# Routing products placed later, one copy dropped, and one constant product ahead of each pair of scores

### What does this kernel compute?

```python
# x, ctx: (32, 64, 256); 8 heads; 16 experts, top 4
def xattn(q, k, v, gamma):                  # heads over channels, 8 channels each
    qh, kh, vh = (a.reshape(B, 8, 8, 256) for a in (q, k, v))
    qk = einsum('bhdq,bhdl->bhql', qh, kh) / sqrt(8)
    return gamma * einsum('bhql,bhdl->bhdq', softmax(qk), vh).reshape(B, 64, 256)

def ffn(h):                                 # h: 2048 rows of 256
    logits = h @ router_weight.T + router_bias
    top_val, top_idx = top_k(logits, 4)
    scores = scatter(softmax(top_val), top_idx)
    gate, up = split(h @ gate_up_proj[e] + gate_up_bias[e])      # even, odd columns
    gate, up = min(gate, 7), clip(up, -7, 7)
    y = ((up + 1) * gate * sigmoid(1.702 * gate)) @ down_proj[e] + down_bias[e]
    return sum_e scores[:, e] * y

x = x + tanh(g_xattn) * xattn(layernorm(x), ctx, ctx, gamma)
x = x + tanh(g_ffn) * ffn(layernorm(x))
```

### What was edited?

The top values are written by the max instruction into their final place, and the copy into it goes. The logits product moves from `at` 12 to 13, the ranks product from `at` 4 to 6, and the three VectorE instructions behind the ranks from `at` 5, 6, 7 to 7, 8, 9. From the second step on, a bf16 product of two constants (`identb` as weights, `ones` as 256 moving columns) is written into the S1 bank just freed, ahead of the scores, which overwrite it.

```diff
-        best = sb("best", [P, 8], F32)
...
                     if at == 15:
                         dve.wait_ge(S["route_link"], done + 1)
-                        nc.vector.max(best[:], lg[:]).then_inc(S["route_link"], 1)
+                        nc.vector.max(top[:, u], lg[:]).then_inc(S["route_link"], 1)
...
                         dve.wait_ge(S["route_link"], done + 2)
-                        nc.vector.tensor_copy(top[:, bass.ds(u, 1)], best[:].unsqueeze(1))
-                        nc.vector.max_index(tidx[:], best[:], lg[:]).then_inc(S["route_link"], 1)
+                        nc.vector.max_index(tidx[:], top[:, u], lg[:]).then_inc(S["route_link"], 1)
...
-                    if at == 5:
+                    if at == 7:
                         dve.wait_ge(S["ranks"], u + 1)
                         nc.vector.tensor_tensor(slot_base[:], RB[:, E:2 * E], e_region, ALU.add).then_inc(S["route_link"], 1)
-                    if at == 6:
+                    if at == 8:
...
-                    if at == 7:
+                    if at == 9:
...
                         if g >= 2:
                             pe.wait_ge(S["max_ready"], g - 1)
+                        if t >= 1:
+                            nc.tensor.matmul(S1[g % 2][:, 0:L], identb[:], ones[:].unsqueeze(1).to_broadcast([P, 2, P]), start=True, stop=True)
...
-                    if at == 4 and s.on(5):
+                    if at == 6 and s.on(5):
...
-                    if at == 12 and s.on(4):
+                    if at == 13 and s.on(4):
```

### Where does the old version spend its time?

The page is one execution under the profiler, slowest core; times in us unless marked ns, Lnnn a source line. Parts: engine busy times, 40 slices in busy tenths (PEclk is TensorE's granted clock), DMA queues, the critical chain, the costliest instruction groups (busy, mean ns, idle before and its releaser), DMA issues.

```text
span 603.7 us, 13208 instructions
## 1 busy us (share of the span) xinstructions
PE 471.4 (78%) x3188; PEld 227.6 (38%) x3189; DVE 477.5 (79%) x1294; ACT 270.0 (45%) x626; POOL 240.7 (40%) x334
## 2 busy tenths in 40 slices
PE   0658778888887888888338999999999999999400
PEld 0112223223222222331213666666666656666300
DVE  4767889989999989954464788887888778887488
ACT  2117777767777767765103333333333333333100
POOL 7522235665666664454450323333333233333300
PEclk9999999979999979995559999999999999999955
DMA  3297455665656665564622222222222222221099
GB/s 106 61 295 227 143 184 182 188 195 163 193 188 189 183 190 172 182 214 134 223 104 66 92 86 85 83 83 69 89 86 76 79 89 81 90 90 44 16 353 328
DMA packets 84460, 86.05 MB, mean 143 GB/s; under 512 B 11178, under 2 KB 74689, under 8 KB 84417
## 3 DMA queue, kind: packets, MB, share of 16 engines
q1 hardware_dynamic: 76464, 67.95, 38.0%
q0 software_dynamic: 6864, 17.32, 7.9%
q10 hardware_dynamic: 1088, 0.26, 0.2%
HBM read 46.68 MB, written 27.93 MB: 124 GB/s over the span
## 4 chain that ended last, share of the span: by engine, by line
PE 52%; DVE 25%; DMA 7%; issue 5%; SPq 5%; ACT 3%; POOL 3%; ACTq 1%; DVEq 0%; POOLq 0%
PE bank L998 21%; DVE mx L706 11%; PE bank L1017 10%; PE bank L875 7%; PE bank L885 6%; DVE xs L847 4%; SPq L299 3%; PE bank L1008 3%; PE bank L1027 3%; DVE work L756 3%; ACT work L553 1%; DMA area<-in_ctx 1%; DMA yd<-work,idxc 1%; DMA work<-att_raw 1%; PE bank L966 1%
## 5 line engine op out<-in xcount | busy, mean ns | idle before, releaser
L706 DVE TENSOR_REDUCE mx<-bank 128x2 f32<-128x512 f32 x256 | 170.8, 678 | 15.2 <-PE bank L892 13.6
L553 ACT ACTIVATE work<-bank 128x512 f32<-128x512 f32 x256 | 150.5, 602 | 70.5 <-PE bank L885 66.5
L998 PE MATMUL bank<-wgu,work 128*128 x316 | 149.1, 594 | 2.3 <-ACT work L620 1.5
L528 POOL DMA_INDIRECT yd<-work,idxc x79 | 77.7, 984 | 177.5 <-DVE work L830 173.9
L885 PE MATMUL bank<-area 64*128 64x256 bf16 x512 | 102.9, 289 | 34.8 <-DVE mx L706 24.8
L892 PE MATMUL bank<-area 62*128 62x256 bf16 x512 | 108.1, 299 | 24.9 <-DMA area<-work 15.7
L875 PE MATMUL bank<-work 128*32 128x256 f32 x1024 | 89.1, 423 | 0.1
L1017 PE MATMUL bank<-wdn,work 128*128 x316 | 81.6, 381 | 2.0 <-ACT work L632 2.0
L885 PEld LDWEIGHTS bank<-area 64*128 64x128 bf16 x512 | 30.9, 96 | 123.5 <-ACT work L553 87.1
L620 ACT COPY work<-bank 128x256 f32<-128x256 f32 x79 | 29.4, 372 | 100.4 <-PE bank L1008 100.4
L820 DVE TENSOR_TENSOR work<-bank,area 128x512 f32<-128x512 f32 x79 | 54.7, 692 | 21.3 <-PE bank L998 18.2
(11 more groups left out here) (137 smaller groups left out, 517.2 us busy)
## 6 DMA issues: line engine op xcount, KB each, us to landing
area<-work SPq DMA_DIRECT2D x192, 64.0 KB
work<-xd SPq DMA_DIRECT2D x79, 136.0 KB, 2.1
wgu<-in_L_ffn_gate_up_proj SPq DMA_DIRECT2D x16, 512.0 KB, 4.1
area<-yd SPq DMA_DIRECT2D x16, 512.0 KB, 8.2
wdn<-in_L_ffn_down_proj SPq DMA_DIRECT2D x16, 256.0 KB, 4.6
att_raw<-area SPq DMA_DIRECT2D x16, 256.0 KB, 4.5
work<-att_raw SPq DMA_DIRECT2D x64, 64.0 KB
area<-_L_ffn_gate_up_proj_bias SPq DMA_DIRECT2D x8, 512.0 KB, 6.9
```

Source lines behind the costliest of these rows:

```text
L528: nc.gpsimd.indirect_dma_start(out=yd, out_offset=IndexOnAxis(idxc[:, slot:slot + 1], 0), in_=ysb[:, slot], in_offset=None, bounds_check=T ...
L553: nc.scalar.activation(prob[:, n % HEADS], ST[n % 2][:], ACT.Exp, scale=SCALE).then_inc(S["exp_ready"], 1)
L706: nc.vector.tensor_reduce(mx[:, t % 2, to:to + 2], S1[at % 2][:].rearrange("p (c l) -> p c l", c=2), AX.X, ALU.max).then_inc(S["max_ready" ...
L998: ins = nc.tensor.matmul(GU[slot % 2][:], xT[:, slot % 2, c * P:(c + 1) * P], wgu[:, e, c], start=(c == 0), stop=(c == HC - 1))
```

### How long did it take before?

| | |
|---|---|
| median of 3 runs | 606.87 us (603.3 to 613.63) |
| profiled execution, its own time | 605.57 us |
| its span | 603.7 us |
| mean granted TensorE clock | 0.922 |
| busy, share of span: PE, DVE, ACT, POOL | 78%, 79%, 45%, 40% |

### What was predicted before the run?

VectorE was taken to bound the attention stage. From 606.9 us, less 4.4 for the copy, plus 4 for late scores, plus 1 for early steps, less 4.5 for the clock, came 603 us, range 593 to 613.

### What happened to the run time?

The edit cost 3.8% of the run time.

The changed kernel takes 629.16 us (626.14 to 630.78, 4 runs) against 607.32 us (603.3 to 613.63, 4 runs) for the kernel before in the same comparison: ratio 1.0377, 95% interval 1.0306 to 1.0447. It is slower by 3.8%. The profiled execution took 629.61 us with a span of 627.8 us, 24.1 us more than before; its mean granted TensorE clock is 0.929. Executions of one kernel differ by some 10 us, and the one profile that is of a slow execution (616.40 us, eight products in the turns with slack) is read for step lengths only.

A forecast was written before the change was run, and what follows sets the result against it.

The forecast's parts named there:

- The pace: In the attention stage VectorE sets the pace, busy all 15.00 us; added TensorE work costs nothing until TensorE is late.
- That just fits on average: Attention stage: fifteen products, 1.5 to 3.0 us, fit 2.98 us of TensorE idle time; late scores cost 4 us in all.
- The size of one product: Each of 240 constant products of 256 columns ahead of the scores takes 0.10 to 0.20 us of TensorE.
- The early steps: In the early steps (60 to 75 us) neither engine is full; the longer turn costs about 1 us more.
- The copy: Dropping the attention stage's copy of top values gives back 0.44 us in about ten of sixteen steps, 4.4 us.
- The places moved: Moving ranks and logits frees TensorE of 0.6 and 0.4 us of waits a step, as slack, not time.
- The clock: Busier TensorE may hold its clock in the attention stage, sparing three stretches of lost VectorE time, 4.5 us.
- The rival named: Attention stage: TensorE becomes the pacing engine, 240 products cost about 0.10 us each, time about 615 us; chance 0.13.
- spared waits: In the rival's sum, waits taken off the products' 24 us together with the copy; no separate size was given.

### Why was the prediction wrong?

The prediction was 603 us, no change beyond 2%, range 593 to 613; 629.16 us were measured, 3.8% slower. **The main cause is the constant product ahead of each pair of scores**, which makes the scores, and with them VectorE's row maxima, come late: with it left out of the changed kernel the time was 609.13 us against 607.24 before (ratio 1.0009), and put alone into the kernel before it made 627.23 us (ratio 1.0299).

- **The pace.** It was said that VectorE sets the pace of the attention stage (steps of 16 pairs) and TensorE is free until it is late. Before the change VectorE was busy 15.00 of 15 us in a middle stretch. With the products it is busy 13.81 us, and the idle time in front of the row maxima rose from 14.2 to 32.1 us, 30.1 of it ended by the scores.
- **The step that failed: "That just fits on average".** Fifteen products of 0.10 to 0.20 us were laid against 2.98 us of TensorE's idle time in 15 us, with a loss of 0.1 us on a sixth of the pairs, 4 us in all. The idle time was not spread over the turns. Behind two turns of four TensorE does value products (eight matmuls with the softmax values) and came to the next scores without a pause; its waits for a maximum stood in front of scores that followed the other two, in five of those eight turns of a step. Eight products a step in the turns with slack made a step 0.48 us longer (15.13 against 14.65 us without products) and the whole kernel 610.85 us; eight in the other, tight turns made it 1.25 us longer and the kernel 622.70 us. Of the 0.48 us about 0.31 is a VectorE comparison that ran beside a GpSimd instruction (0.52 us instead of 0.21), so the products in the slack turns cost about 0.02 us each by themselves, an estimate from these steps. All sixteen make a step of 16.30 us, where most steps of the kernel before took 15.03. In the whole kernel the products cost 20.0 us (629.16 against 609.13 without them), where 4 us and 1 us for the early steps were put, less 4.5 us for the clock.
- **The size of one product.** A product was given 0.10 to 0.20 us of TensorE. The upper bound is what was measured: 0.21 us from the product's start to that of the scores. With 16 columns instead of 256 the gap was still 0.11 us and the kernel took 619.16 us, so 0.10 us is the other 240 columns and the rest is not. The Trainium skill, page "TensorE: Matmul & The Clock Gate", section "The mechanism" of Part 3, says that a weight load overlaps a running matmul only if it goes to other rows of the array; the scores use 62 or 64 rows of the array, the constant product all 128. By that rule the scores' weights could not be loaded beside it. The trace agrees there: the product is recorded from 189.66 us and the scores' first weight load from 189.87. But it also has the second weight load of the same scores, onto the same 64 rows, from 189.88 us, beside their first matmul, recorded from 189.87 for 0.28 us, where the rows differ from the page. No run here put the product on half the rows, so the cause of the 0.11 us is not shown.
- **The early steps.** They were given 1 us, and this term was too small too. The first reciprocal, which ends these steps, starts at 78.44 instead of 72.67 us, 5.8 us later, and without the products at 72.07. The early steps have no routing work, so VectorE has less to do between maxima (13.05 of 15 us), and the stretch of 60 to 75 us now shows TensorE at 13.30 us and VectorE at 10.86.
- **The copy.** It was to give 4.4 us, at 0.44 us in each of ten steps. With the copy dropped alone the kernel took 607.78 us against 607.49 (ratio 1.0032, interval 0.9994 to 1.0070), no gain. The mean of 0.44 us hid two things: 0.16 us where nothing was in its way, and up to 0.71 us where it ended together with a GpSimd instruction that had started earlier. Taken out, that wait moved to the next comparison, 0.66 us instead of 0.21. With the routing products placed later as well, and no constant products, the comparison took 0.21 us in each step up to 250 us and a step at full clock 14.65 us instead of 15.03; the clock then fell in every other step and the gain was lost (609.13 us). The Trainium skill, page "SBUF — State Buffer", section "SBUF: two separate sides", describes a port pair that VectorE and GpSimd share, "an **exclusive lock**, not a bandwidth split", so that, where both need it, the later instruction waits for all of the earlier one. The ends at 170.24 and 170.20 us, and at 186.58 and 186.50 us, agree with that.
- **The places moved.** They did free TensorE: 6.5 and 5.1 us of waits for routing inputs are gone. That this is slack and no time held for the whole kernel: with the products it took 629.16 us with the moves and 627.23 us without them and with the copy. It did not hold in a step, where TensorE had become late: 16.30 us with the moves and without the copy, 16.73 the other way round. The moves were not run alone.
- **The clock.** The product was to hold it, for 4.5 us. In the profiled executions that is about what happened: before, two steps with a fall of the clock took 16.88 and 16.86 us against 15.03, 3.7 us in all, and the changed kernel has none until 285 us. The first fall before came after a stretch in which TensorE was busy 0.87 of 2.00 us; without the products a stretch of 0.86 us had no fall behind it. Without the products, steps with a fall took 16.08 us and those at full clock 14.65, and they came by turns, 15.37 us on average. So the products buy part of their price back, and a step with all sixteen is still longer (16.30 us) than that average, and than all but one of those with a fall. With eight in the slack turns no fall came up to 255 us, and a step took 15.13 us, less than the average; the kernel still took 610.85 us against 609.13 without products.
- **The rival named** had the right mechanism, TensorE as the pacing engine, at 615 us, and about the right price: 0.10 us for each of 240 products. All sixteen made a step at full clock 1.65 us longer, 0.10 us each, and the whole kernel was 20.0 us slower with them than without, 0.08 us each. Its time was too low for what it took off, 4.4 us for the copy and, as its sum needs, some 11.5 us for spared waits, and neither showed in the kernels' times. It had a chance of only 0.13.

Of the 24.1 us by which the profiled span grew, 18.3 lie before the last maximum (5.8 in the early steps, 12.1 in the twelve steps between the reciprocals that follow, 0.4 behind) and 2.7 between it and the count of rows, where the clock is down in both kernels. The remaining 3.1 us lie behind the count. How the 2.7 us depend on the moment the clock falls was seen, not tested.

### What carries over to other kernels?

Idle time of an in-order engine is worth something only in the turns where it lies. Before filler work is put in, list the engine's turns and see which ones already run without a pause: eight products a step in turns with slack cost 0.06 us each, eight in turns without it 0.16 us each, against steps at full clock. And before an instruction's mean is counted as a saving, look at its shortest instance and at what runs on the engines beside it: a copy with a mean of 0.44 us and a minimum of 0.16 was mostly waiting, and the wait stayed when it went. It left only when other instructions were placed elsewhere too.

### What was not expected of the hardware?

- A 16-column product on the whole array held the scores behind it for 0.11 us, more than the 0.10 us that the other 240 columns added.
- A VectorE copy of 8 values a partition took 0.16 to 0.71 us, with the long ones ending beside a GpSimd instruction that had started first.
- TensorE's granted clock fell in every other step of one kernel whose TensorE was busy about 12.3 of 15 us, and in none of the kernels with eight products a step, busy 13.2 and 12.5 to 12.8 us in most stretches up to 255 us. The busy share alone does not order these kernels; what does stays open.
